# Matmuls that nobody reads in six waits of TensorE, in a chain of four image blocks on eight cores

## The chip, the cores and the metric

The kernel runs on the 8 cores of one Trainium2 chip. Each core computes one of the 8 images of the batch; the cores exchange nothing. The time is that of the slowest core, in microseconds on the device, as a median of several executions. Lower is better.

## The reference

Four blocks follow each other on an image of 128 channels and 32 x 32 pixels. Cut to what is computed:

```python
x = L0(x)   # linear attention with normalised Q, K; 1x1 conv; two 3x3 convs; h*x + x
x = L1(x)   # three dilated depthwise convs + pointwise; softmax over 1024 x 1024; 1x1 conv; x + Fp
x = L2(x):  # the third stage
    y = (x - mean(x)) * rsqrt(var(x) + eps) * gn_w + gn_b        # over all of an image
    y = 2x2 average of y; y, gate = w_in @ y                     # 16 x 16 pixels, 64 + 64 channels
    y = silu(depthwise3x3(y))
    rows, cols = forward and backward scans of s = (1-d)*s + d*v # d = sigmoid(wd @ y + bd), v = wv @ y + bv
    y = w_out @ (0.5*(rows + cols) * sigmoid(gate)); x = x + bilinear_resize(y, 32 x 32)
x = L3(x):  # the fourth stage
    h = relu(bn1(w1 @ x))                                        # 32 channels
    off = conv3x3(h, woff) + boff                                # 18 offsets and 9 masks for each pixel
    h = sum over 9 taps of w2 @ (bilinear sample of h at the offsets * sigmoid(mask))
    x = relu(bn3(w3 @ relu(bn2(h))) + x)
```

## The kernel before

Each core keeps its whole image in SBUF, channels on the partitions, and all of PSUM is cut into eight banks of 512 fp32 columns. The kernel is one block with a program for each engine, written out by hand; the order of the work on an engine is the order of its program, and semaphores (`wait_ge`, `then_inc`) are all that orders the engines among each other. There is no planner. TensorE (`pe`) executes its matmuls strictly in that order. Large convolutions are done in fp32r, with a high and a low part of each operand; the small products of the third stage are plain fp32.

The part around the change is the third stage and the start of the fourth, on TensorE from L494 to L540. Ahead of it stand the last products of the softmax (`sums_spread(1)`, whose matmuls are L304). Then, each after a wait for VectorE (`dve`) or ScalarE (`act`):

- L498 and L500 sum the channels' means and deviations over all channels (one column each), after `stat` and `dev`. VectorE and ScalarE make of them the scale and shift of the group norm and apply them to the averaged image (L896), which gives `y0`.
- L502 and L503 are the products of `y0` with `winY` and `winG`; ScalarE copies the first into a padded image (L665, L666). L506 multiplies x2 with `w1T` ahead of its time, into banks 1 and 2, for the fourth stage. Meanwhile VectorE runs the nine taps of the depthwise convolution (L902 to L905) and forms `y2` (L907).
- L508 and L509 are the products of `y2` with `wd` and `wv`; ScalarE's sigmoid (L672) and VectorE's scans (L916, L917) give `yg` (L924).
- L511 is the product of `yg` with `wout`; ScalarE copies it (L677), VectorE resizes it to x3 (L930 to L939).
- L516 adds the product of x3 with `w1T` to banks 1 and 2, a half of the image at a time; ScalarE (L688) and VectorE (L950, L958) write four shifted copies of the result, S4.
- `offsets(0)` (L521) is the offset convolution over half of S4; ScalarE adds the bias (L693). L540 transposes S4 into the quad table, which VectorE (L960) and ScalarE (L696) copy out of PSUM, and SyncE writes to DRAM (L233). `offset_columns` (L529) turns the offsets; VectorE computes the indices `ix` from them (up to L986). `offsets(1)` and its columns follow.

GpSimd (`pool`) waits for the table in DRAM and the first half of the indices and issues 72 indirect gathers (L287). VectorE weights and sums what they bring, TensorE multiplies it (L551), and the last products and relus end the kernel.

`identr` is a 128 x 128 identity in fp32r, `xs[:, 0, :]` the high part of the input image; both are written early and stay as they are. Bank 5 was last read by ScalarE's exponentials, bank 3 by VectorE's product L870, which increments `zr`.

Of the kernel before, what the change touches and what calls it, by code (L numbers as in the profile page):

```python
# [57 lines left out]
def build(nc, x, first, rest, convs, table, out):  # L58
    with ExitStack() as ctx:
        def sb(name, shape, dt=F32):  # L60
            return ctx.enter_context(nc.sbuf_tensor(name, shape, dt))
# [5 lines left out]
        def w(name):  # L67
            t, at = (wa, AT_FIRST) if name in AT_FIRST else (wt, AT_REST)
            a, n = at[name]
            return t[:, a:a + n]  # L70
# [6 lines left out]
        def bank(i, n=1):  # L77
            return psum[:, i * HALF:(i + n) * HALF]
# [5 lines left out]
        identr = sb("identr", [128, 128], F32R)  # L84
# [13 lines left out]
        xs = sb("xs", [128, 2, N], F32R)  # L98
# [86 lines left out]
        S = {}  # L185
# [11 lines left out]
        def half_of(ap, h):  # L197
            return ap[:, h * HALF:(h + 1) * HALF]
# [93 lines left out]
        def _(pe):  # L292
            mm = nc.tensor.matmul
# [96 lines left out]
            for h in range(2):  # L390
                pe.wait_ge(S["x1h"], h + 1)
                pe.wait_ge(S["x1l"], h + 1)
                for n, i in enumerate(DORDER):
                    for dx in range(3):
                        c0 = PADD + (dx - 1) * DIL[i]
                        for part in range(2):
                            m = mm(bank(3 * h + n)[0:96, :], wf[:, i, dx].rearrange("p y r -> p (y r)"),  # L397
                                   x1p[:, part, image_rows(h), c0:c0 + W],
                                   start=dx == 0 and part == 0, stop=dx == 2 and part == 1)
                    m.then_inc(S["tap_ps"], 1)  # L400

            for n, i in enumerate(DORDER):
# [3 lines left out]
                for h in range(2):  # L406
                    b = ((6, 7), (0, 3), (1, 4))[n][h]
                    mm(bank(b)[0:m_out, :], w("sel")[0:96, 0:m_out], Y[0:96, i, image_rows(h), :],  # L408
                       start=True, stop=True).then_inc(S["f_ps"], 1)
# [83 lines left out]
            sums_spread(1)  # L493


            pe.wait_ge(S["zeroed"], 9)
            pe.wait_ge(S["stat"], 1)
            mm(bank(0)[:, 0:1], mean[:], mv[:, 0:1], start=True, stop=True).then_inc(S["gn_ps"], 1)  # L498
            pe.wait_ge(S["dev"], 1)
            mm(bank(7)[:, 0:1], mean[:], gs[:, 1:2], start=True, stop=True).then_inc(S["gn_ps"], 1)  # L500
            pe.wait_ge(S["y0"], 1)
            mm(bank(4)[:, 0:NP], w("winY"), y0, start=True, stop=True).then_inc(S["yw_ps"], 1)  # L502
            mm(bank(5)[:, 0:NP], w("winG"), y0, start=True, stop=True).then_inc(S["yw_ps"], 1)  # L503

            for h in range(2):
                mm(bank(1 + h), w("w1T"), half_of(x2[:].rearrange("p a b -> p (a b)"), h), start=True, stop=False)  # L506
            pe.wait_ge(S["y2"], 1)
            mm(bank(6)[:, 0:NP], w("wd"), y2, start=True, stop=True).then_inc(S["dv_ps"], 1)  # L508
            mm(bank(7)[:, 0:NP], w("wv"), y2, start=True, stop=True).then_inc(S["dv_ps"], 1)  # L509
            pe.wait_ge(S["yg"], 2)  # L510
            mm(bank(0)[:, 0:NP], w("wout"), yg, start=True, stop=True).then_inc(S["z2_ps"], 1)  # L511


            for h in range(2):
# [11 lines left out]
            def offset_columns(h):  # L526
# [3 lines left out]
                           w("sum4")[:, 0:OFFS], start=True, stop=True)  # L530
                m.then_inc(S["offT_ps"], 1)

            pe.wait_ge(S["s4a"], 5)
            pe.wait_ge(S["s4v"], 3)
            offsets(0)
# [598 lines left out]
```

## Time and profile before

| | us |
|---|---|
| time, median of 3 runs | 258.73 (257.94 to 258.77) |
| the profiled execution, its own time | 259.95 |
| span of its slowest core (core 1) | 257.9 |
| TensorE busy (matmuls) on core 1 | 130.0 (50%) |
| VectorE busy | 107.1 (42%) |
| GpSimd busy | 98.4 (38%) |
| ScalarE busy | 55.1 (21%) |

The profile is of one execution; its page is of the slowest core, and the other cores can be asked too. Times in the rows are microseconds from the start of the core's span. L298 is line 298 of the kernel. PE is TensorE's matmuls, PEld its weight loads, DVE VectorE, ACT ScalarE, POOL GpSimd, SPq the DMA queue of SyncE. PEclk is the clock that TensorE was granted: 1.00 is the full one of 2.4 GHz, 0.50 half of it; in between, it changed within the stretch.

### The profile page before, as it was taken

The numbers are of one execution on the slowest core, as the hardware profiler recorded it, in microseconds if no ns is written. First come the engines' busy times: TensorE is split into PE (matmuls) and PEld (weight loads), VectorE is DVE, ScalarE is ACT, GpSimd is POOL, SyncE is SP. The second block draws the span as 40 slices with busy tenths as digits, with TensorE's granted clock in tenths as the row PEclk, the third lists the DMA queues.
The fourth block names the chain that finished last, engine by engine and source line by source line (L and its number), as shares of the span: only waits on it lengthen the run. The fifth ranks groups of instructions, "written<-read, shape, count | busy, mean of one in ns | idle before, by whom it ended". The sixth has DMA issues, their size and how long they took to land.

```text
span 257.9 us, 1621 instructions; the slowest of 8 cores (250.4 to 257.9 us)
## 1 busy us (share of the span) xinstructions
PE 130.0 (50%) x481; PEld 80.2 (31%) x481; DVE 107.1 (42%) x257; ACT 55.1 (21%) x112; POOL 98.4 (38%) x101
## 2 busy tenths in 40 slices
PE   0499789999997988956416940101101011010121
PEld 0487667777633424334101620000000000000010
DVE  0573570422679610164668273243222432234332
ACT  2474210111673545134105210000000000000002
POOL 9000056000000000043003048777778877778720
PEclk9999779999998556595755555555555555555555
DMA  6910000000000000000000110000000000000002
GB/s 145 299 59 3 0 1 0 0 4 0 0 0 0 0 3 0 0 0 0 0 0 0 41 52 2 3 1 1 1 1 1 1 0 0 0 1 1 1 0 81
DMA packets 4488, 4.52 MB, mean 18 GB/s; under 512 B 2401, under 2 KB 3584, under 8 KB 4352
## 3 DMA queue, kind: packets, MB, share of 16 engines
q10 hardware_dynamic: 576, 2.39, 3.0%
q1 hardware_dynamic: 1600, 1.97, 2.6%
q0 software_dynamic: 2304, 0.06, 0.7%
q8 instruction: 4, 0.07, 0.1%
q14 instruction: 4, 0.03, 0.0%
HBM read 7.96 MB, written 1.11 MB: 35 GB/s over the span
## 4 chain that ended last, share of the span: by engine, by line
PE 40%; issue 26%; DVE 19%; ACT 5%; DMA 5%; POOL 4%; POOLq 0%; DVEq 0%; SPq 0%; ACTq 0%
PE psum L370 11%; DVE G L1006 4%; PE psum L298 4%; POOL G L287 4%; PE psum L397 3%; PE psum L449 3%; DMA wa<-in_first 3%; PE psum L441 3%; PE psum L304 2%; DVE G L1008 2%; DVE mx L839 2%; PE psum L408 2%; DVE kvt L1011 2%; DVE E L1013 2%; DVE work L905 2%
## 5 line engine op out<-in xcount | busy, mean ns | idle before, releaser
L287 POOL DMA_INDIRECT G<-quad_table,ix x72 | 76.6, 1064 | 31.4 <-issue 19.1
L551 PE MATMUL psum<-E,w2d 128*128 128x256 f32 x16 | 9.8, 713 | 78.5 <-DVE E L1013 50.1
L1006 DVE TENSOR_TENSOR G<-G,wq 128x512 f32<-128x512 f32 (+1 forms) x19 | 12.6, 664 | 60.2 <-DMA G<-quad_table,ix 60.2
L551 PEld LDWEIGHTS psum<-E,w2d 128*128 128x128 f32 x16 | 4.0, 311 | 83.7 <-issue 43.1
L370 PE MATMUL psum<-attn,c 128*128 128x512 f32 x108 | 28.3, 425 | 3.1 <-ACT c L606 2.7
L262 POOL TENSOR_TENSOR work<-x 128x256 f32<-128x256 f32 x2 | 1.4, 718 | 70.1 <-DVE x L872 70.1
L370 PEld LDWEIGHTS psum<-attn,c 128*128 128x128 f32 x108 | 21.5, 200 | 9.4 <-issue 3.5
L705 ACT ACTIVATE kvt<-psum,bnb,bns 128x256 f32<-128x256 f32 x1 | 0.6, 563 | 97.9 <-PE psum L551 97.9
L256 POOL MEMSET G<- 128x9216 f32 x1 | 7.8, 7792 | 28.2 <-DVE c L718 28.2
L839 DVE TENSOR_REDUCE mx<-psum 128x1 f32<-128x1024 f32 x8 | 9.5, 1220 | 2.6 <-PE psum L420 2.6
L298 PE MATMUL psum<-wkvq,xs 128*128 128x256 f32 x24 | 4.9, 386 | 9.8 <-DVE xs L718 9.8
L441 PE MATMUL psum<-f 96*128 96x512 f32 x16 | 8.9, 631 | 1.3 <-ACT E L646 1.0
L278 POOL TENSOR_TENSOR res<-x 128x512 f32<-128x512 f32 x2 | 2.6, 1286 | 17.5 <-DVE x L939 17.5
L397 PE MATMUL psum<-x1p,wf 128*96 128x512 f32 x36 | 9.1, 411 | 0.0
L1008 DVE TENSOR_TENSOR G<-G 128x256 f32<-128x256 f32 (+1 forms) x19 | 7.8, 410 | 0.6
L298 PEld LDWEIGHTS psum<-wkvq,xs 128*128 128x128 f32 x24 | 4.7, 298 | 9.7 <-DVE wkvq L718 9.7
L420 PE MATMUL psum<-f 96*128 96x512 f32 x16 | 6.7, 515 | 1.7 <-DVE mx L839 1.7
L827 DVE COPY Y<-psum 32x512 f32<-32x512 f32 (+3 forms) x9 | 5.9, 654 | 2.3 <-PE psum L397 2.0
L397 PEld LDWEIGHTS psum<-x1p,wf 128*96 128x96 f32 x36 | 5.9, 164 | 3.0
L441 PEld LDWEIGHTS psum<-f 96*128 96x128 f32 x16 | 3.9, 276 | 9.0 <-issue 3.3
L304 PEld LDWEIGHTS psum<-wt,rcol 128*128 128x128 f32 x32 | 6.0, 280 | 2.2 <-issue 1.9
L304 PE MATMUL psum<-wt,rcol 128*128 128x128 f32 x32 | 6.6, 381 | 0.0
(218 smaller groups left out, 239.6 us busy)
## 6 DMA issues: line engine op xcount, KB each, us to landing
G<-quad_table,ix POOLq DMA_INDIRECT x72
wt<-in_rest ACTq DMA_DIRECT2D x1, 1119.5 KB, 13.0
G<-in_convs SPq DMA_DIRECT2D x1, 576.0 KB, 12.2
G<-in_convs ACTq DMA_DIRECT2D x1, 576.0 KB, 13.9
quad_table<-work SPq DMA_DIRECT2D x1, 576.0 KB, 3.5
xin<-in_x SPq DMA_DIRECT2D x1, 512.0 KB, 6.9
wa<-in_first ACTq DMA_DIRECT2D x1, 385.0 KB, 7.1
out_x<-res SPq DMA_DIRECT2D x1, 256.0 KB, 2.5
```

What stands on the lines that cost most here:

```text
L256: g.memset(G[:], 0.0).then_inc(S["gzero"], 1)
L287: pool.indirect_dma_start(G[:, k, t, :], None, table, bass.IndirectOffsetOnAxis(ap=ix[:, TAPS * t + k:TAPS * t + k + 1], axis=0), bounds_c ...
L298: m = mm(out, lhsT(i), rhs(j), start=start and n == 0, stop=stop and n == 2)
L304: m = mm(out[:, 128 * t:128 * (t + 1)], rcol[:, HT * i + t:HT * i + t + 1].to_broadcast([128, 128]), w("ident"), start=True, stop=True)
L370: m = mm(bank(banks[h]), cw[:, i, tap * C:(tap + 1) * C], attn[:, j, dy + HR * h:dy + HR * h + HR, dx:dx + W], start=n == 0, stop=n == 26)
L397: m = mm(bank(3 * h + n)[0:96, :], wf[:, i, dx].rearrange("p y r -> p (y r)"), x1p[:, part, image_rows(h), c0:c0 + W], start=dx == 0 and p ...
L441: mm(softmax_bank(9 * g + 1 + j), f3[:, 128 * j:128 * (j + 1)], half_of(f2, g), start=True, stop=True)\
L449: m = mm(bank((1, 4)[g])[32 * i:32 * i + 32, :], f1T[:, j, :], exps[j], start=half == 0, stop=half == 1)
L551: mm(bank(2)[:, 0:T * CB], w2d[:, k, :], flipped[k], start=k == 0, stop=k == TAPS - 1).then_inc(S["conv_ps"], 1)
L839: v.tensor_reduce(mx[:, t:t + 1], bank(b, 2), AX_X, ALU.max).then_inc(S["mx"], 1)
L1006: v.tensor_tensor(four, four, wq[:, a:b, k, :].unsqueeze(3).to_broadcast([128, b - a, 4, CB]), ALU.mult).then_inc(S["gw"], 1)
L1008: v.tensor_tensor(Gk[:, :, 0:64], Gk[:, :, 0:64], Gk[:, :, 64:128], ALU.add).then_inc(S["gw"], 1)
```

## The change

A helper `running(b, n)` issues n matmuls of 128 x 128 weights (`identr`) and 512 columns (half of the image's high part) into bank b, each with start and stop. Nothing reads what they write. They stand in TensorE's program ahead of six of its waits, and one wait for `zr` is added ahead of the first that writes bank 3.

```diff
             sums_spread(1)
 
 
+            def running(b, n):
+
+                for _ in range(n):
+                    mm(bank(b), identr[:], half_of(xs[:, 0, :], 0), start=True, stop=True)
+
+            running(5, 8)
             pe.wait_ge(S["zeroed"], 9)
             pe.wait_ge(S["stat"], 1)
             mm(bank(0)[:, 0:1], mean[:], mv[:, 0:1], start=True, stop=True).then_inc(S["gn_ps"], 1)
             pe.wait_ge(S["dev"], 1)
             mm(bank(7)[:, 0:1], mean[:], gs[:, 1:2], start=True, stop=True).then_inc(S["gn_ps"], 1)
+            pe.wait_ge(S["zr"], 2)
+            running(3, 4)
             pe.wait_ge(S["y0"], 1)
             mm(bank(4)[:, 0:NP], w("winY"), y0, start=True, stop=True).then_inc(S["yw_ps"], 1)
             mm(bank(5)[:, 0:NP], w("winG"), y0, start=True, stop=True).then_inc(S["yw_ps"], 1)
 
             for h in range(2):
                 mm(bank(1 + h), w("w1T"), half_of(x2[:].rearrange("p a b -> p (a b)"), h), start=True, stop=False)
+            running(3, 8)
             pe.wait_ge(S["y2"], 1)
             mm(bank(6)[:, 0:NP], w("wd"), y2, start=True, stop=True).then_inc(S["dv_ps"], 1)
             mm(bank(7)[:, 0:NP], w("wv"), y2, start=True, stop=True).then_inc(S["dv_ps"], 1)
+            running(3, 10)
             pe.wait_ge(S["yg"], 2)
             mm(bank(0)[:, 0:NP], w("wout"), yg, start=True, stop=True).then_inc(S["z2_ps"], 1)
+            running(3, 8)
 
 
             for h in range(2):
...
                 m.then_inc(S["offT_ps"], 1)
 
+            running(3, 8)
             pe.wait_ge(S["s4a"], 5)
             pe.wait_ge(S["s4v"], 3)
             offsets(0)
```

## Rows read from the trace of the kernel before

**Rows 1.** Spans of the cores: us from first to last instruction, mean granted clock.

```profile
core 1: 257.9 us, clock 0.672
...
core 4: 250.4 us, clock 0.704
```

**Rows 2.** Page, 40 slices of the span: TensorE's granted clock in tenths.

```profile
PEclk9999779999998556595755555555555555555555
```

**Rows 3.** Timeline of core 1: start, us, engine, line, operation, idle before and its releaser.

```profile
115.32 0.35 PE L498 MATMUL psum<-mv,mean 128*128 128x1 f32 x2 [2.57 <-DVE mv L878]
...
118.68 1.22 PE L502 MATMUL psum<-work,wt 128*128 128x256 f32 x2 [1.84 <-DVE work L896]
...
120.00 0.38 ACT L665 ACTIVATE ypad<-psum 64x256 f32<-64x256 f32 x1 [1.22 <-PE psum L502]
...
126.30 1.15 PE L508 MATMUL psum<-work,wt 128*128 128x256 f32 x2 [2.66 <-DVE work L907]
...
127.49 0.47 ACT L672 ACTIVATE work<-psum,wt 128x256 f32<-128x256 f32 x1 [1.70 <-PE psum L508]
...
131.76 1.22 PE L511 MATMUL psum<-work,wt 128*128 128x256 f32 x2 [3.45 <-DVE work L924]
133.02 0.55 ACT L677 ACTIVATE work<-psum 128x256 f32<-128x256 f32 x3 [5.05 <-PE psum L511]
...
135.51 3.82 PE L516 MATMUL psum<-x,wt 128*128 128x512 f32 x4 [2.53 <-DVE x L939]
...
137.71 4.02 ACT L688 ACTIVATE S<-psum,bnb,bns 32x512 f32<-32x512 f32 x5 [4.14 <-PE psum L516]
...
141.78 1.93 PE L521 MATMUL psum<-S,wt 128*32 128x512 f32 x8 [2.45 <-ACT S L688]
...
145.65 0.69 DVE L960 COPY work<-psum 128x512 f32<-128x512 f32 x1 [4.19 <-PE psum L540]
...
149.18 0.18 DVE L986 TENSOR_SCALAR ix<-ixf 128x36 uint32<-128x36 f32 x1
...
150.80 1.18 POOL L287 DMA_INDIRECT G<-quad_table,ix  x1 [12.27 <-DMA quad_table<-work]
```

**Rows 4.** Core 1 by stretches: busy us by engine (instructions), then granted clock, DMA.

```profile
114.00:116.00 2.00, 0.35 (x2) 0.30 (x2) 1.36 (x6) 0.01 (x1) 1.64 (x3) 1.00 0.00 0
116.00:118.00 2.00, 0.59 (x2) 0.50 (x2) 0.98 (x6) 0.92 (x2) 1.72 (x4) 0.54 0.00 0
...
120.00:122.00 2.00, 2.00 (x4) 1.04 (x4) 1.11 (x3) 1.14 (x3) 0.00 (x0) 0.50 0.00 0
122.00:124.00 2.00, 1.65 (x3) 0.34 (x1) 1.86 (x5) 0.00 (x0) 0.00 (x0) 0.75 0.00 0
124.00:126.00 2.00, 0.00 (x0) 0.00 (x0) 1.45 (x4) 0.42 (x1) 0.00 (x0) 1.00 0.00 0
126.00:128.00 2.00, 1.70 (x4) 1.10 (x4) 0.25 (x2) 0.47 (x1) 0.00 (x0) 0.60 0.00 0
```

**Rows 5.** The chain that ended last, core 1: start, us, what, instructions.

```profile
48.91 13.44 PE psum L370 x54
...
85.51 0.85 PE psum L420 x2
...
146.43 3.45 DMA quad_table<-work
```

**Rows 6.** Timeline of core 3, where L508 ran at full clock.

```profile
121.16 0.70 PE L508 MATMUL psum<-work,wt 128*128 128x256 f32 x2 [2.13 <-DVE work L907]
...
121.89 0.47 ACT L672 ACTIVATE work<-psum,wt 128x256 f32<-128x256 f32 x1 [1.25 <-PE psum L508]
```

**Rows 7.** Timeline of core 4, where L521 ran at full clock.

```profile
134.77 1.07 PE L521 MATMUL psum<-S,wt 128*32 128x512 f32 x8 [2.45 <-ACT S L688]
...
137.34 0.69 DVE L960 COPY work<-psum 128x512 f32<-128x512 f32 x1 [2.89 <-PE psum L540]
```

**Rows 8.** Page, costliest groups: the gathers, busy, mean ns, idle before and its releaser.

```profile
L287 POOL DMA_INDIRECT G<-quad_table,ix x72 | 76.6, 1064 | 31.4 <-issue 19.1
```

## The prediction

> **What bounds the kernel now.** I read the spans of the cores first [rows 1]: the time is that of the slowest core, core 1 with 257.9 us, and core 4 runs the same program in 250.4 us with a higher mean clock. Then the line of the granted clock [rows 2]: the convolutions run at full clock, the stretch from the group norm to the offsets mostly at half. Then the timeline of core 1 in that stretch [rows 3]. It is one chain: a matmul, a read of its result, some VectorE or ScalarE steps, the next matmul. TensorE waits in it six times, for 2.57, 1.84, 2.66, 3.45, 2.53 and 2.45 us, the longest waits of the stretch, and each ends with the last operand of the next matmul. The chain ends where the quad table has been written and GpSimd starts its 72 gathers at 150.80; from there to the end at 257.9 all hangs on the gathers [rows 8], which don't use TensorE's clock. So a microsecond saved ahead of the gathers on the slowest core is a microsecond of the kernel, unless the gathers' start has another bound.
>
> What the six waits cost is not the waiting, which belongs to the other engines, but what TensorE does behind them. The stages of core 1 [rows 4] show it: from 114 to 116, at 1.00, TensorE is busy 0.35 us of 2.00; the clock then falls to half (0.54 in the next 2 us). From 120 to 122 TensorE is busy throughout, at half, and 1.65 us of the next 2; the clock is back at 1.00 by 124 to 126, when nothing runs, and by 126 to 128 it has fallen again (0.60), just as the next matmul starts. The clock follows the work with a delay, and this stretch hands the full clock to the waits and the half clock to the matmuls.
>
> **What the change adds.** 46 matmuls of 512 columns in the form of the convolutions (fp32r, 128 rows by 128 columns, a weight load each): 8 ahead of L498, 4 ahead of L502, 8 ahead of L508, 10 ahead of L511, 8 ahead of L516 and 8 ahead of L521. It adds one wait, for the second product of the softmax's sums, which the statistics already stand behind, so it is over when TensorE comes to it. Nothing is moved, no DMA is added, and no other engine has an instruction more.
>
> Price of one: 54 such matmuls of the second convolution take 13.44 us, 0.249 each, at full clock; at half clock two matmuls of the same columns take 0.85 us, 0.425 each [rows 5]. TensorE works in order, so the row of idle matmuls must end before the operand lands. At full clock they take 8 x 0.249 = 1.99 of 2.57, 4 x 0.249 = 1.00 of 1.84, 1.99 of 2.66, 2.49 of 3.45, 1.99 of 2.53, 1.99 of 2.45 us: they fit everywhere, with 0.46 us to spare at the tightest. At half clock the first, third, fourth, fifth and sixth don't: 3.40, 3.40, 4.25, 3.40, 3.40 us, late by 0.83, 0.74, 0.80, 0.87 and 0.95. The second would still fit (1.70). So the waits hide them at one level of the clock and not at the other. The core enters the stretch at full clock (1.00 up to 116, rows 4), so the first row fits and keeps it there.
>
> **What the change gives.** I count, on core 1, from the start of each matmul to the start of the step that reads it [rows 3], and what that is at full clock.
> - L508 to the sigmoid L672: 1.19 us on core 1 (127.49 less 126.30). Core 3 happened to run this pair at full clock: 121.89 less 121.16 is 0.73 [rows 6]. Gain 0.46.
> - L502 to L665, the same shape, 1.32 us at half clock. Other cases with this shape wholly at half: L511 to L677, 1.26. At full clock 0.73, so 0.53 for L511, and the same 0.53 taken off L502.
> - L516 to the first relu L688: 2.20 us, twice the columns. No row shows it at full clock. Its gain lies between that of half its columns, 0.53, and twice that, 1.06; the streaming doubles and only the fixed part doesn't, so I take 0.95. Behind it the five relus of ScalarE take 4.02 us in one queue [rows 3], and the second half of x3 lands early enough for them, so a faster second L516 gives nothing more.
> - L521 to the copy of the table's second part, L960: 3.87 us on core 1 (145.65 less 141.78). On core 4 the full clock held for L521 and some of the transposes: 137.34 less 134.77 is 2.57 [rows 7]. Gain 1.30 as shown there; the most is half of 3.87, 1.94, if every transpose also ran at full clock. I take 1.30, a row.
> - The two one-column matmuls of the group norm, L498 and L500, stream almost nothing: I count 0. Bounds: a loss of nothing, since the four matmuls ahead of L502 fit at either level, and a gain of 0.2.
>
> Then the table's write of 3.45 us [rows 5] and the start of the gathers follow unchanged. Sum: 0.46 + 0.53 + 0.53 + 0.95 + 1.30 = 3.77 us. The upper end takes 1.06 and 1.94: 4.5 us.
>
> Off that comes what stays at half clock. Some of the waits are longer after the change: the work behind them shrinks and the operand comes when VectorE has it. Ahead of L508 about 2.4 us stay empty: 6.30 us from L665 to L508 [rows 3], less 1.9 for the products with winG and w1T (half of the 3.65 us that TensorE still works from 120 on at mostly half clock, rows 4) and 1.99 for the eight; all an estimate. In the group norm 0.58 (2.57 - 1.99) and 0.84 us (1.84 - 1.00) stay empty around two matmuls of one column. A stretch with 0.35 us of work in 2 dropped the clock in rows 4; one with two microseconds of work on each side may or may not. I put it at one step of 0.5 us lost in about half of the cases, 0.25. That leaves 3.5 us.
>
> The profiled execution took 259.95 us, 2.06 over its span; it goes to 259.95 - 3.5 = 256.4. The three runs shown have a median of 258.73, 1.2 below it; with the same sum 258.73 - 3.5 = 255.2 us.
>
> **The rivals.**
> - *Part of it stays at half.* The idle matmuls keep the clock in some waits only, because the pauses between them are long enough to drop it. For it: the drop after 114 to 116, and the mixed clocks of the present stretch. Against it: TensorE would be busy for more than half of each of the six waits. If the gains of L502 and L508 are lost and those of L516 and L521 are half, 0.53 + 0.48 + 0.65 = 1.7 us are left: 257.0 us.
> - *Eight cores at dense work are granted less.* The idle matmuls of all cores fall together, and each core gets a clock between its two rows. Against it: the convolutions run on eight cores too, and core 1's clock stands at 9 tenths or more in nearly all of them [rows 2]. If each step stops halfway between its two rows (L508 at 0.96, between 1.19 and 0.73), 3.77 becomes 1.9 us: 256.8 us. The Trainium skill, "TensorE: Matmul & The Clock Gate", Part 1, "Seeing it yourself", says that a die with three or more cores at dense matmuls goes to 13/16 of the clock; by that figure the gains would be about three quarters of those above and the kernel near 256, an estimate from the page.
> - *Slower: the idle matmuls run at half clock and overrun.* If the clock is not granted to them, five rows end after their operand, and each delays the chain in which they stand: 0.74 + 0.80 + 0.87 + 0.95 = 3.4 us without the first, which starts at full clock: 262.1 us. It decides at the spacing that just fits, 2.45/8 = 0.31 to 3.45/10 = 0.345 us for one matmul, between the two rows 0.249 and 0.425. For it: two stretches of this trace in which TensorE is busy and stays at half (120 to 122 in rows 4; the matmuls of 0.425 in rows 5). Against it: the first of these was followed by the full clock, and the convolutions in this very form are at full clock.
> - *No change: the gathers have another bound.* GpSimd also waits for the indices, which are done at 149.36 on core 1, 0.5 us ahead of the table (146.43 + 3.45 = 149.88) [rows 3, 5]. They come from the same L521 over L529, so they gain with it; they could cap the last gain at about 0.5 plus what they gain, not the whole. Or the slowest core is set by the softmax stage and not by this one: true, but every core has this stage behind it, so all get the gain. A change within 0.3% (0.78 us, about what a measurement of this kernel can tell) needs a fall of the clock in nearly every wait, with gains and overruns that cancel: 258.6 us.
>
> **Chances and range.** Forecast, full clock in most of the stretch, 3 to 4.5 us: 0.66. Part at half, 1 to 3 us: 0.16. Eight cores granted less: 0.04. No change: 0.07. Slower: 0.07. Predicted 255.2 us. The forecast's own range is 254.2 (4.5 us) to 255.7; the shown runs spread over 0.8 us, so I put the low end at 253.8, and the high end at 257.2, which takes in most of the second and third case. Faster by over 0.3%: 0.86; within: 0.07; slower: 0.07.
>
> **What would show it.** Right: the granted clock of the slowest core at 1.00 through most of the stretch from the statistics to the table; L502, L508 and L511 read after about 0.75 to 0.8 us instead of 1.2 to 1.3; L516 after about 1.25; L960 about 2.6 us after L521 or less; the waits before L498, L502, L508, L511, L516 and L521 still ended by VectorE or ScalarE, not by TensorE's own queue; the gathers starting some 3.5 us earlier in relation to the end of the softmax, and as long as before. Wrong: idle matmuls spaced by 0.43 us ahead of a late real one, or a full clock with the gathers waiting for the indices.

## The result, and the profile after

The changed kernel takes 255.19 us (median of 4 runs, 254.41 to 256.51) beside 258.75 us for the kernel before on the same chip (4 runs, 257.94 to 259.22): a ratio of 0.9871, with a 95% interval from 0.9822 to 0.992. That is 3.56 us less; predicted were 255.2 us and 3.5 us less. The profiled execution took 255.39 us, with 253.3 us for the span of its slowest core, which is core 6 now.

The lines of the kernel moved: L499 is the idle matmul, L504 and L506 are the two sums of the group norm (L498 and L500 before), L510 and L511 the products with winY and winG, L514 the one ahead of its time, L517 and L518 those with wd and wv, L521 that with wout, L527 the product of x3, L532 the offset convolution, L552 the transposes. ScalarE's and VectorE's lines are 12 higher than before.

The spans of the cores, after (answers to [rows 1]): us, mean granted clock.

```profile
core 6: 253.3 us, clock 0.724
core 7: 245.7 us, clock 0.752
```

The granted clock over the span, after (answers to [rows 2]).

```profile
PEclk9999759999999595597999855555555555555555
```

The stage from the statistics to the offsets lies in slices 18 to 23 of the 40. They read 957555 before and 979998 now: one short fall on core 6 in place of a half clock nearly throughout on core 1. The windows of core 6 say when (columns as in [rows 4]).

```profile
114.00:116.00 2.00, 1.42 (x6) 0.90 (x6) 1.15 (x6) 1.03 (x2) 1.73 (x4) 1.00 0.00 0
116.00:118.00 2.00, 1.22 (x3) 1.05 (x4) 0.69 (x3) 0.66 (x2) 0.51 (x2) 0.67 0.00 0
118.00:120.00 2.00, 2.00 (x4) 1.14 (x4) 1.01 (x3) 1.15 (x3) 0.00 (x0) 0.50 0.00 0
120.00:122.00 2.00, 2.00 (x7) 1.13 (x6) 1.86 (x5) 0.00 (x0) 0.00 (x0) 0.98 0.00 0
122.00:124.00 2.00, 1.11 (x5) 0.56 (x3) 1.45 (x4) 0.42 (x1) 0.00 (x0) 1.00 0.00 0
```

Every later window up to 142 stands at 1.00. The timeline of core 6, after (answers to [rows 3]):

```profile
110.24 0.61 PE L304 MATMUL psum<-wt,rcol 128*128 128x128 f32 x4
110.60 2.10 PE L499 MATMUL psum<-xs,identr 128*128 128x512 f32 x8
...
113.41 0.35 PE L504 MATMUL psum<-mv,mean 128*128 128x1 f32 x2 [0.71 <-DVE mv L890]
...
116.78 1.22 PE L510 MATMUL psum<-work,wt 128*128 128x256 f32 x2 [1.02 <-DVE work L908]
...
118.09 0.38 ACT L677 ACTIVATE ypad<-psum 64x256 f32<-64x256 f32 x1 [1.43 <-PE psum L510]
...
124.40 0.70 PE L517 MATMUL psum<-work,wt 128*128 128x256 f32 x2 [1.29 <-DVE work L919]
...
125.14 0.47 ACT L684 ACTIVATE work<-psum,wt 128x256 f32<-128x256 f32 x1 [1.25 <-PE psum L517]
...
129.40 0.70 PE L521 MATMUL psum<-work,wt 128*128 128x256 f32 x2 [1.54 <-DVE work L936]
129.75 2.22 PE L499 MATMUL psum<-xs,identr 128*128 128x512 f32 x8
130.13 0.55 ACT L689 ACTIVATE work<-psum 128x256 f32<-128x256 f32 x3 [4.52 <-PE psum L521]
...
131.81 2.50 DVE L951 SCALAR_TENSOR_TENSOR x<-work 128x256 f32<-128x256 f32 x4
132.63 1.13 PE L527 MATMUL psum<-x,wt 128*128 128x512 f32 x2 [0.67 <-DVE x L951]
...
133.88 4.03 ACT L700 ACTIVATE S<-psum,bnb,bns 32x512 f32<-32x512 f32 x5 [3.19 <-PE psum L527]
134.35 1.67 DVE L962 TENSOR_SCALAR S<-psum,bns,bnb 32x512 f32<-32x512 f32 x2
...
137.69 0.42 DVE L970 TENSOR_SCALAR S<-S 32x512 f32<-32x512 f32 x1
138.26 1.07 PE L532 MATMUL psum<-S,wt 128*32 128x512 f32 x8 [0.89 <-DVE S L970]
...
140.39 0.69 DVE L972 COPY work<-psum 128x512 f32<-128x512 f32 x1 [2.27 <-PE psum L552]
...
145.53 1.18 POOL L287 DMA_INDIRECT G<-quad_table,ix  x1 [9.86 <-DMA quad_table<-work]
```

Each of these waits is ended by VectorE (the last one, ahead of the offset convolution, by ScalarE before the change), so the rows of idle matmuls end in time; what TensorE does behind the waits is shorter. Two rows of the kernel before, from the timeline of core 1, are needed beside it and were not shown: the end of the softmax's last products, and VectorE's last step ahead of the offset convolution.

```profile
111.70 1.05 PE L304 MATMUL psum<-wt,rcol 128*128 128x128 f32 x8
...
141.04 0.42 DVE L958 TENSOR_SCALAR S<-S 32x512 f32<-32x512 f32 x1
```

The stage, from the end of the softmax's last products to the first gather, took 150.80 - 112.75 = 38.05 us on the slowest core before and 145.53 - 110.85 = 34.68 us on the slowest after. Over all eight cores its mean went from 37.91 to 34.85 us (3.06 less), and the longest after (35.64) is shorter than the shortest before (36.81). By its steps, slowest core against slowest core:

| step | before | after | gain | predicted |
|---|---|---|---|---|
| winY product to its read (L510 to L677) | 1.32 | 1.31 | 0.01 | 0.53 |
| wd product to the sigmoid (L517 to L684) | 1.19 | 0.74 | 0.45 | 0.46 |
| wout product to its read (L521 to L689) | 1.26 | 0.73 | 0.53 | 0.53 |
| x3 product to the first relu (L527 to L700) | 2.20 | 1.25 | 0.95 | 0.95 |
| first relu to the offset convolution (L700 to L532) | 4.07 | 4.38 | -0.31 | 0 |
| offset convolution to the table's copy (L532 to L972) | 3.87 | 2.13 | 1.74 | 1.30 |
| table's copy to the first gather | 5.15 | 5.14 | 0.01 | 0 |
| sum | | | 3.38 | 3.77, less 0.25 |

The rest of the stage is the same to 0.02 us on these two cores. On others the last step is not: from the table's copy to the first gather two cores took 6.03 and 6.12 us before, five took 5.47 to 6.09 us after, the rest 5.13 to 5.16. The table's write takes 3.8 to 4.4 us there in place of 3.4 or 3.5; no run shows why. Without this step the mean of the eight cores fell from 32.53 to 29.33 us, by 3.20.

The gathers (answers to [rows 8]) are as before, with 76.6 us busy then:

```profile
L287 POOL DMA_INDIRECT G<-quad_table,ix x72 | 74.9, 1041 | 31.5 <-issue 21.6
```

The two profiled executions differ by more than the stage, 259.95 - 255.39 = 4.56 us. Of that 112.75 - 110.85 = 1.90 is where the stage began on the slowest core; the change has no part in it, as the softmax ends anywhere between 103.7 and 112.8 us on the cores of these two executions. The stage gave 3.37, and from the first gather to the end it is 0.7 us longer (107.1 on core 1, 107.8 on core 6). That last difference goes with the core: before, core 6 took 108.4 us for it.

### The profile page after: what moved, and what is told of

Same layout as the page of the kernel before. It is cut to its first block, busy times and chain, and to the rows that moved or that the text cites. A ratio compares the mean times of both kernels' runs of the same rounds, so it can differ in the third digit from the quotient of the medians.

```text
span 253.3 us, 1713 instructions; the slowest of 8 cores (245.7 to 253.3 us)
## 1 busy us (share of the span) xinstructions
PE 130.7 (52%) x527; PEld 84.2 (33%) x527; DVE 106.9 (42%) x257; ACT 54.9 (22%) x112; POOL 96.7 (38%) x101
## 4 chain that ended last, share of the span: by engine, by line
PE 37%; POOL 27%; DVE 12%; issue 12%; DMA 5%; ACT 4%; POOLq 1%; DVEq 0%; SPq 0%; ACTq 0%
POOL G L287 27%; PE psum L370 12%; PE psum L298 4%; PE psum L397 4%; DMA wa<-in_first 3%; PE psum L441 2%; PE psum L449 2%; DVE mx L851 2%; PE psum L304 2%; PE psum L408 2%; DVE work L917 2%; DMA quad_table<-work 1%; PE psum L462 1%; PE psum L460 1%; DVE S L962 1%
## 5 line engine op out<-in xcount | busy, mean ns | idle before, releaser
L287 POOL DMA_INDIRECT G<-quad_table,ix x72 | 74.9, 1041 | 31.5 <-issue 21.6
L370 PE MATMUL psum<-attn,c 128*128 128x512 f32 x108 | 29.1, 434 | 3.1 <-ACT c L618 2.7
L370 PEld LDWEIGHTS psum<-attn,c 128*128 128x128 f32 x108 | 22.1, 207 | 9.6 <-issue 3.5
L499 PE MATMUL psum<-xs,identr 128*128 128x512 f32 x46 | 13.0, 424 | 0.0
L499 PEld LDWEIGHTS psum<-xs,identr 128*128 128x128 f32 x46 | 8.5, 188 | 2.6 <-issue 1.0
L441 PE MATMUL psum<-f 96*128 96x512 f32 x16 | 8.2, 586 | 1.4 <-ACT E L658 1.1
L420 PE MATMUL psum<-f 96*128 96x512 f32 x16 | 6.7, 515 | 1.7 <-DVE mx L851 1.7
L802 DVE SCALAR_TENSOR_TENSOR attn<-psum,wt,attn 128x512 fp32r<-128x512 f32 x2 | 1.4, 747 | 12.3 <-ACT attn L625 12.3
## 6 DMA issues: line engine op xcount, KB each, us to landing
G<-in_convs SPq DMA_DIRECT2D x1, 576.0 KB, 11.9
```

The source lines that it names most:

```text
L287: pool.indirect_dma_start(G[:, k, t, :], None, table, bass.IndirectOffsetOnAxis(ap=ix[:, TAPS * t + k:TAPS * t + k + 1], axis=0), bounds_c ...
L370: m = mm(bank(banks[h]), cw[:, i, tap * C:(tap + 1) * C], attn[:, j, dy + HR * h:dy + HR * h + HR, dx:dx + W], start=n == 0, stop=n == 26)
L420: m = mm(bank(b + h), f2[:, 128 * t:128 * (t + 1)], half_of(f3, h), start=True, stop=True)
L441: mm(softmax_bank(9 * g + 1 + j), f3[:, 128 * j:128 * (j + 1)], half_of(f2, g), start=True, stop=True)\
L499: mm(bank(b), identr[:], half_of(xs[:, 0, :], 0), start=True, stop=True)
```

## The experiments

The theory: the idle matmuls hold the granted clock at 1.00 in the waits, the real matmuls behind them run at full clock, and each step of the table gains by itself. Rivals: it isn't the clock but that TensorE was busy with other instructions until shortly before (a matmul that starts behind another might have less to set up); only some of the rows carry the gain; the rows' length matters little as long as they run at full clock.

**Same instructions, hardly any work.** 46 matmuls of 2 columns.

```diff
-                    mm(bank(b), identr[:], half_of(xs[:, 0, :], 0), start=True, stop=True)
+                    mm(bank(b)[:, 0:2], identr[:], half_of(xs[:, 0, :], 0)[:, 0:2], start=True, stop=True)
```

> The 46 matmuls stay where they are, each with its weight load, but stream 2 columns instead of 512. Theory (the gain is the granted clock, and the clock follows what the array streams): the clock is as in the kernel before, half over most of the stretch; the six steps are read after 1.2 to 1.3 us (256 columns) and 2.2 us (L527) again, and the time is that of the kernel before, 258.7 us (257.9 to 259.3). Rival (TensorE or its queue only has to be awake when the operand lands, whatever it executes): the steps stay at 0.74 to 0.80 and 1.25 us and the time at 255.2 us.

Measured: 259.17 us beside 259.03 for the kernel before, ratio 1.0006 (0.9982 to 1.0031). Timeline of core 5:

```profile
117.68 1.22 PE L510 MATMUL psum<-work,wt 128*128 128x256 f32 x2 [1.16 <-DVE work L908]
...
130.82 1.22 PE L521 MATMUL psum<-work,wt 128*128 128x256 f32 x2 [1.52 <-DVE work L936]
131.48 2.06 PE L499 MATMUL psum<-xs,identr 128*128 128x2 f32 x8
...
134.57 3.54 PE L527 MATMUL psum<-x,wt 128*128 128x512 f32 x4 [1.03 <-DVE x L951]
...
136.77 3.97 ACT L700 ACTIVATE S<-psum,bnb,bns 32x512 f32<-32x512 f32 x5 [4.14 <-PE psum L527]
```

The x3 product is read 136.77 - 134.57 = 2.20 us after its start, as before the change, and the stage takes 37.83 us in the mean. Ahead of the wout product TensorE was idle for 1.52 us here and for 1.54 with the change, so it comes to it as recently from other matmuls; the product takes 1.22 us here and 0.70 there. The windows around it, on the same core (columns as in [rows 4]):

```profile
128.00:130.00 2.00, 1.30 (x7) 1.21 (x6) 1.93 (x4) 0.00 (x0) 0.00 (x0) 0.50 0.00 0
130.00:132.00 2.00, 1.18 (x4) 1.00 (x4) 0.74 (x2) 0.00 (x0) 0.00 (x0) 0.50 0.00 0
```

The clock is at half where the change has it at 1.00. The same number of instructions without the columns doesn't hold the clock, and without the clock nothing is gained.

**The first four rows alone.**

```diff
-            running(3, 8)
 
 
             for h in range(2):
...
-            running(3, 8)
             pe.wait_ge(S["s4a"], 5)
```

> Only the first four rows (8, 4, 8, 10), none ahead of the products with x3 (L526 here) and of the offsets (L530). Theory: the steps of L510, L517 and L521 are as in the changed kernel; behind L521 the clock falls on part of the cores, since only a product of 256 columns stands in 5 us, so the product with x3 is read after 1.25 to 2.2 us and the table part after 2.1 to 3.9 us. Time 256.7 us (256.0 to 257.8). Rival (each row helps only the matmul right behind it): the steps of x3 and of the offsets are wholly as before on every core, 2.2 and 3.9 us, and the time is 257.5 us or more.

Measured: 257.63 us beside 259.03, ratio 0.9956 (0.9931 to 0.9981); stage 36.77, 1.14 less than before. Timeline of core 1, where the clock fell after the wout product (L526 is the x3 product here):

```profile
128.60 0.70 PE L521 MATMUL psum<-work,wt 128*128 128x256 f32 x2 [1.54 <-DVE work L934]
...
131.84 3.82 PE L526 MATMUL psum<-x,wt 128*128 128x512 f32 x4 [2.53 <-DVE x L949]
...
134.03 4.03 ACT L698 ACTIVATE S<-psum,bnb,bns 32x512 f32<-32x512 f32 x5 [4.14 <-PE psum L526]
```

The wout product gains in full (0.74) on all cores. The x3 product, without its row, gains nothing or 0.1 us (2.10 to 2.20) on cores 1, 4 and 5. On the other five the full clock lasted into it (1.25 to 1.30) and was gone for the offsets: from the offset convolution to the table's copy 3.58 to 3.87 us there. On core 1 it is the other way round: the clock is back at 1.00 for the offsets, with no row ahead of them, and they take 2.12 us. So a row doesn't help only the product right behind it, but on no core did the four rows give both of the last two steps in full.

**The last two rows alone.** The edit takes out the other four.

> Only the last two rows, 8 ahead of the product with x3 and 8 ahead of the offsets. Theory: the core comes to the first of them at half clock on most cores, so these 8 are spaced by 0.43 us, take 3.4 us where 2.5 are free, and the product with x3 starts up to 0.9 us late; but they raise the clock, so that product, the second row and the offsets with the transposes run at full clock: 0.5 to 0.95 and 1.7 us gained, 0.3 to 0.9 lost. Time 257.2 us (256.5 to 258.0). Rival (the clock needs the whole stretch busy): overrun of 0.9 twice and no gain, 260 us.

Measured: 257.81 us beside 259.03, ratio 0.9963 (0.9937 to 0.9989); stage 36.21, 1.70 less. Timeline of core 0 (L517 is the wout product here, L523 the x3 product):

```profile
129.05 1.22 PE L517 MATMUL psum<-work,wt 128*128 128x256 f32 x2 [3.45 <-DVE work L932]
129.71 3.98 PE L499 MATMUL psum<-xs,identr 128*128 128x512 f32 x8
...
133.49 2.19 PE L523 MATMUL psum<-x,wt 128*128 128x512 f32 x4
...
134.70 3.97 ACT L696 ACTIVATE S<-psum,bnb,bns 32x512 f32<-32x512 f32 x5 [3.84 <-PE psum L523]
```

The first row starts at half clock: its eight matmuls take 3.98 us, and the x3 product starts behind them without a wait, 0.74 us after its operand where it was 0.05 (so on six cores, 0.45 on two). But the row raises the clock for what follows: the product is read after 1.21 us (1.14 to 1.29 on the others, 1.64 on core 6), and the table's copy starts 2.13 us behind the offset convolution on all eight cores. The overrun of the slower rival is real, 0.69 us a row, and it is paid once, not row after row. The two parts add up: 1.14 + 1.70 = 2.84 of the 3.06 us, and without the step with the table's write 1.49 + 1.66 = 3.15 of the 3.20.

**Every row twice as long.**

```diff
-            running(5, 8)
+            running(5, 16)
...
-            running(3, 4)
+            running(3, 8)
```

and so on: 16, 8, 16, 20, 16, 16.

> All rows doubled (16, 8, 16, 20, 16, 16). Theory: the clock is full throughout, also in the two places where it falls in the changed kernel (gain up to 0.5 us), and the rows overrun: at 0.25 us each they take 4.1 where 2.6 are free ahead of the statistics, 2.05 of 2.2, 4.1 of 4.25 ahead of L517, 5.1 of 3.9, 4.1 of 3.1 and 4.1 of 2.6 us: late by 1.5, 0, 0, 1.2, 1.0 and 1.5 us, 5.2 in sum, so 260.0 us (259.0 to 261.0). Rival (a matmul whose operand is there passes the others, or the waits have more room than read): under 257 us.

Measured: 257.81 us beside 259.03, ratio 0.996 (0.9924 to 0.9997); stage 36.34. Timeline of core 3:

```profile
126.95 5.01 PE L499 MATMUL psum<-xs,identr 128*128 128x512 f32 x20
...
130.53 0.59 DVE L936 TENSOR_TENSOR work<-work 64x256 f32<-64x256 f32 x1
131.80 0.59 PE L521 MATMUL psum<-work,wt 128*128 128x256 f32 x2
...
134.11 2.52 DVE L951 SCALAR_TENSOR_TENSOR x<-work 128x256 f32<-128x256 f32 x4
...
137.10 3.98 ACT L700 ACTIVATE S<-psum,bnb,bns 32x512 f32<-32x512 f32 x5 [4.12 <-PE psum L527]
```

The window over the stage, on the same core:

```profile
114.00:148.00 34.00, 31.48 (x149) 22.72 (x147) 21.85 (x65) 10.55 (x22) 6.40 (x9) 1.00 0.06 18
```

The clock stays at 1.00 through the stage on all eight cores, so the price is that of the overrun alone: the wout product starts 131.80 - 131.12 = 0.68 us after its operand. Over the six rows it is 1.00, 0.05, 0, 0.63, 1.05 and 0.37 us late, 3.1 together, and not the 5.2 expected; the time lies between the theory's and the rival's. The idle times from which I had worked that out understate the room: a matmul's end is modelled, and the next one starts before it. After the change a row on core 6 begins at 129.75 while the product ahead of it ends at 130.10 (129.40 + 0.70), so this wait has 0.35 us of room that the idle figure lacks. That would account for most of what the first and the fourth row lack of the expected lateness (0.5 and 0.6 us), but not for the sixth (1.1 us). There the row starts behind the second x3 product, whose operand is on time (the resize ends at 136.63), while the relus behind the late first one end at 141.08: 4.45 us of room, and 138.11 - 134.31 = 3.80 after the change.

**Denser rows.** 10, 2, 7, 17, 16, 11 and 12 matmuls; the two stand in a wait that had none.

```diff
-            running(5, 8)
+            running(5, 10)
...
+            running(5, 2)
             pe.wait_ge(S["dev"], 1)
```

> Longer rows, cut to the room that the traces of the change and of the doubled rows show (10 ahead of the statistics, 2 ahead of L505's second sum, 7, 17, 16, 11 and 12 behind). Theory (in the changed kernel the clock still falls once on every core, either ahead of the product with winY or ahead of the one with wd, because the pauses left there are too long): the clock stays full on all cores up to the offsets, the product with winY is read after 0.80 us on all eight (4 of 8 in the change's profile), nothing overruns by more than 0.1 us, and the stage from the end of the softmax to the first gather takes 33.7 us on the mean of the cores instead of 34.0; time 0.3 us under the change. Rival (the falls come from the work of all eight cores, not from the pauses): falls remain or spread and the time is no better than the change's.

Measured: 255.04 us beside 258.84, ratio 0.985 (0.9809 to 0.9891); stage 34.40 (the expectation's 34.0 for the change is 34.85 as counted here). A window over the stage and the timeline, core 6 (L511 is the winY product here):

```profile
112.00:140.00 28.00, 26.39 (x115) 17.65 (x113) 18.79 (x44) 9.54 (x19) 6.32 (x9) 1.00 0.00 1
...
116.35 0.70 PE L511 MATMUL psum<-work,wt 128*128 128x256 f32 x2 [0.34 <-DVE work L909]
...
117.14 0.38 ACT L678 ACTIVATE ypad<-psum 64x256 f32<-64x256 f32 x1 [0.92 <-PE psum L511]
```

The granted clock stands at 1.00 from the statistics through the table's copy on every core, so the falls that the change left are gone with the pauses filled, and with more work on all eight cores. The winY product is read after 0.79 us instead of 1.31 on every core, and no row is late. The change itself, run once more beside it:

> The change itself once more, beside the three, for the comparison on one chip. 3.1 to 3.6 us under the kernel before by every theory; the stage from the end of the softmax to the first gather again 34.0 us on the mean of the cores, with one fall of the clock on each.

It took 255.96 us, ratio 0.9889 (0.984 to 0.9939); stage 34.82, with the winY product at half clock on six cores. The denser rows a second time:

> The denser rows without a tail row again, beside the run with ScalarE's early instruction on the same chip: 255.0 (254.4 to 256), no core late at the last product's read, tail 11.3 us.

255.98 us beside 258.91, ratio 0.9887 (0.9834 to 0.994); stage 34.27. The gain over the change is 0.4 to 0.6 us of the stage in the mean of the cores; 0.3 to 0.4 of it lies ahead of the table's copy, the rest is the table's write. In the times it doesn't stand out: the intervals of the ratios overlap.

**A row ahead of the last product of the kernel,** where TensorE waits and then runs at half clock up to the end.

```diff
             for k in range(TAPS):
+                if k == TAPS - 1:
+                    running(3, 26)
                 pe.wait_ge(S["flip"], 2 * k + 2 + (k == TAPS - 1))
```

> The change, and 26 more matmuls of the same form ahead of the last tap's product (L565), in the 9 us in which TensorE waits for the last gathers. Theory: they first run at half clock and then raise it, end before the last operand, and the last product and the four of w3T (L572) run at full clock: 1.24 to about 0.75 and 1.25 to about 0.75 us; from the last gather to the end 10.3 us instead of 11.3, so 1.0 us under the change. Rival (the clock has fallen again when the operand lands, or the row overruns): no gain, or up to 1.5 us more.

Measured: 258.98 us beside 258.84, ratio 0.9975 (0.9935 to 1.0015), where the change alone took 255.96. From the last gather to the end four cores gained (10.1 to 10.7 us instead of about 11.3). Cores 1 and 6 took 11.2 as before, with the last product at half clock, and cores 5 and 7 took 13.87 and 16.19. Timeline of core 7 (L565 is the last product, L719 the relu that reads it):

```profile
242.48 0.70 PE L565 MATMUL psum<-kvt,w2d 128*128 128x256 f32 x2 [0.97 <-issue]
248.63 0.56 ACT L719 ACTIVATE kvt<-psum,bnb,bns 128x256 f32<-128x256 f32 x1 [105.67 <-remote]
```

The last product runs at full clock (0.70) and is done at 243.18; ScalarE, which only waits for it, reads it at 248.63, 5.5 us late. The same with the denser rows:

> Both: the longer rows and the 26 at the end. Theory: the gains add, 1.3 us under the change, 4.5 to 5 us under the kernel before. Rival (more work on eight cores takes clock away elsewhere): less than the better of the two alone.

258.75 us, ratio 1.0005 (0.9972 to 1.0038): seven cores took 10.15 to 10.31 us, a microsecond less each, and core 7 took 17.47, with ScalarE 6.7 us late. Two runs ask whether the streaming does it: the row with 2 columns, and the row with 13 matmuls.

> The change plus a row of 26 idle matmuls ahead of the last tap of the fourth stage, as in the run with the tail row, but each of 2 columns instead of 512: the same instructions, almost no streaming. If ScalarE's late read of the last product (3 to 7 us on one or two cores in the two runs with the full row) comes from the streaming ahead of it, it is gone here on all eight cores, the clock stays at half there, the tail from the last gather to the end is 11.3 us as in the change, and the time is the change's, 255.2 to 256. If it comes from the number of TensorE's instructions queued at that place, one or two cores are late again by 3 us or more and the time is 257.5 to 259.

259.98 us (256.84 to 267.13, 4 runs) beside 259.49; its runs lie too far apart for a comparison of times. Timeline of core 5:

```profile
243.24 1.22 PE L566 MATMUL psum<-kvt,w2d 128*128 128x256 f32 x2 [3.64 <-DVE kvt L1028]
249.16 0.56 ACT L720 ACTIVATE kvt<-psum,bnb,bns 128x256 f32<-128x256 f32 x1 [106.09 <-remote]
```

> The change plus a row of 13 idle matmuls of 512 columns instead of 26 ahead of the last tap; it ends some 5 us before the operand, so the clock should be back at half when the last product runs (tail 11.3 us as in the change). If the late read comes from the full clock falling while ScalarE waits, it depends on the gap and 13 should bring it rarely: 255.2 to 256. If any row of that streaming ahead of the last product brings it, one or two cores are late again and the time is 257.5 to 259.

259.17 us, ratio 0.9945 (0.9894 to 0.9996); ScalarE late by 4.4 us on core 5. Without streaming, and with the last product at half clock (1.22), one core is late all the same. So neither the full clock nor streamed columns are needed for it; what the five kernels with a late core have in common is the row of instructions in that place. The last run asks whether the lateness is ScalarE's own, after 100 us without work:

```diff
+            act.wait_ge(S["conv_ps"], TAPS - 1)
+            a_(spare[:, 0:1], ones[:, 0:1], ACT.Relu)
             act.wait_ge(S["conv_ps"], TAPS)
```

> The denser rows with the tail row of 26, and one more instruction for ScalarE: a one-column relu that nobody reads, which waits for the eighth of the nine products in the last bank, ahead of ScalarE's wait for the ninth. In the runs with a tail row ScalarE read the last product 3 to 7 us late on one or two cores, whatever the row streamed. If the lateness is ScalarE's own, in the first instruction after its 100 us of waiting, it falls on the new instruction, about 10 us earlier, where nothing hangs on it; the read of the last product follows the product at once on all cores, the tail from the last gather is 10.2 us, and the time is that of the denser rows less 1: 253.9 to 254.3 (estimate). If the lateness is of TensorE's signal for the last product, one or two cores stay late by 3 us or more at that read: 257.5 to 259.

258.79 us beside 258.91, ratio 0.9982 (0.9939 to 1.0026). Timeline of core 3:

```profile
233.89 0.20 ACT L720 ACTIVATE spare<-ones 128x1 f32<-128x1 f32 x1 [90.96 <-issue]
...
242.97 0.70 PE L566 MATMUL psum<-kvt,w2d 128*128 128x256 f32 x2 [1.05 <-DVE kvt L1030]
248.89 0.56 ACT L722 ACTIVATE kvt<-psum,bnb,bns 128x256 f32<-128x256 f32 x1 [14.79 <-remote]
```

The early instruction starts 0.04 us after the end of the eighth product, as it should, and the read of the ninth is 5.2 us late on core 3 and 4.9 on core 1. The time stays 2.8 us above that of the denser rows alone (255.98). So it isn't the first instruction after ScalarE's long wait. Whether TensorE's signal is late or ScalarE's sight of it stays open.

## Why the prediction was right, and where it wasn't

- **The bound** was read rightly: 3.06 us off the stage on the mean of the cores are 2.9 to 3.6 us off the time (255.96 beside 258.84; 255.19 beside 258.75), and the gathers took the same as before. "Every core has this stage behind it, so all get the gain" holds: all eight are shorter, whichever is the slowest. That the table's write follows unchanged holds on the slowest core, and not on five others, which lost 0.3 to 0.9 us there; before the change two cores had that too. The rival that the gathers are bound by their indices falls: the first gather is still released by the table's write.
- **The mechanism** was the clock, as the run with 2 columns shows. The forecast's first rival, part at half, is true of one step and no more. The second, eight cores granted less, is refuted: with rows twice as long the granted clock stands at 1.00 on all eight cores, and twenty idle matmuls take 5.01 us, 0.25 each, what the convolutions take [rows 5]. In the kernel before, too, all eight stand at 1.00 from 39 to 76 us, where core 0 has TensorE busy for 9.56 to 10 of each 10 us (windows from 40 to 70). The Trainium skill, "TensorE: Matmul & The Clock Gate", Part 1, "Seeing it yourself", gives 13/16 of the clock for a die with three or more cores at dense matmuls; no run here shows that level, with TensorE busy on all eight cores.
- **The terms for L508, L511 and L516** came out as predicted, 0.45, 0.53 and 0.95. The last was an estimate between once and twice the smaller product's gain.
- **The term for L502** failed on the slowest core and on half of the cores: 0.80 us on cores 0, 1, 5 and 7, 1.32 on the others. The loss was in the sum, as "one step of 0.5 us lost in about half of the cases", and its place was among the three named: the waits of the group norm stay partly empty, and core 6 enters the product while the clock falls (0.67 from 116 to 118). On the four others the fall comes at L517 and costs about 0.1 us at most.
- **The term for L521 was mis-sized**: 1.74 us, not 1.30. I took the row of core 4 [rows 7], in which some of the transposes still ran at half; with the clock held from the row ahead to the end, all run at full clock, and the measured gain is nearer to the other end, 1.94.
- **"A faster second L516 gives nothing more"**, with the five relus as one queue of 4.02 us, missed the engine beside them. Before, ScalarE's relus ended last, at 141.73, and VectorE's at 141.46. After, the x3 product is ready at 133.88 but VectorE is in the resize until 131.81 + 2.50 = 134.31, starts its relus at 134.35 and ends at 138.11, 0.20 after ScalarE (133.88 + 4.03 = 137.91). The offset convolution also starts 0.15 us behind it instead of 0.05. That gives 0.3 us back.
- So the total of 3.5 against 3.38 on the slowest cores stands on three errors that cancel in part: 0.44 too little for the transposes, 0.31 not seen at the relus, 0.27 too little taken off for L502. That the total came within 0.1 us, and the time within 0.01, is luck; the same kernel took 255.96 us in its second measurement.
- **The slower rival** was priced from the idle figures, which understate the room. At half clock the row of eight ahead of the x3 product took 3.78 us (129.71 to 133.49 on core 0), not 3.40, in a wait with 3.09 us of room (to 132.80), not 2.53. It is 0.69 us late, not the 0.87 worked out for that wait, and the row itself brings the clock back, so four late rows in sequence, 3.4 us, did not come about.

## What to carry to other kernels

Where a chain of short matmuls alternates with waits for other engines, read the granted clock against the timeline: if the clock is full in the waits and half in the matmuls, rows of idle matmuls in the waits can give back about two fifths of each matmul step (3 us in six waits here). Size a row by what fits at full clock, and take the room of a wait from the starts of its matmuls, not from the idle time alone. Behind each step that gets faster look for the engine that ends last next, and try every place for such a row by itself: the same row lost 3 us at the end of this kernel.

## What the runs showed that I had not expected

- In the changed kernel each core's clock falls exactly once in the stage: 0.1 to 1.1 us ahead of the winY product on cores 2, 3, 4 and 6, 0.5 to 0.7 us behind the start of the wd product on the others.
- A row of 13 or 26 idle matmuls ahead of the kernel's last product, streaming or not, makes ScalarE read that product 3 to 7 us late on one or two of the eight cores, not always the same ones, in all five profiles with such a row. The cause is not settled. In the kernels without that row, the one before among them, no profiled core took over 11.9 us from the last gather to the end.
